# Recurrent stage of a fused eight-layer kernel: the next sequence's front begins three units sooner, with its store of keys and values; the stage's weights are asked for by the expert layer ahead of it

## The diff under test

The unit at which each part of the next front runs is taken from u + 3 in place of u, on VectorE, ScalarE, TensorE and GpSimd. The second sequence's moments, root and normalising therefore stand ahead of the first unit. The store of k and v is asked for after the spread of unit 11 in place of unit 13. The nine weight loads of the stage move to the sync queue of the expert layer before it, behind its last gate load, into buffers that live over both layers; to make room for these, that layer's running total lies in raw expert weights that are no longer read. Both layers are now wrapped in an outer clean-up.

```diff
@@ -1651,7 +1651,9 @@
         gate = sb("gate", [P, GATES, BANK])
         h = sb("h", [P, RING, BANK])
         h_parts = [sb("h_high", [P, RING, BANK], F32R), sb("h_low", [P, RING, BANK], F32R)]
-        part, total = sb("part", [P, BANK]), sb("total", [P, 2, BANK])
+        part = sb("part", [P, BANK])
+
+        total = raw.w1[:, 0:2, :]
 
         with nc.Block() as block:
 
@@ -1679,6 +1681,8 @@
                         wait_past(sp, gated, c * E + (e - GATES + 1))
                         src = gates_dram[e:e + 1, c * BANK:(c + 1) * BANK].broadcast_to([P, BANK])
                         sp.dma_start(gate[:, e % GATES, :], src).then_inc(gate_in[e % GATES], 16)
+                        if behind is not None and c == CHUNKS - 1 and e == E - 1:
+                            behind.load(sp)
                 if out_dram is not None:
                     store_chunk(CHUNKS - 1)
                     sp.wait_ge(stored, 16 * CHUNKS)
+class RecurrentWeights:
+
+
+    def __init__(self, core, ctx, w):
+        core.stage = "rec"
+        self.w = w
+        sb = lambda n, shape: core.sbuf(ctx, n, shape)
+        self.wq, self.wk, self.wv, self.wg, self.wo = (sb(n, [P, D]) for n in ("wq", "wk", "wv", "wg", "wo"))
+        self.g1, self.g2 = sb("g1", [16, D]), sb("g2", [16, D])
+        self.g_bias, self.norm = sb("g_bias", [P, 1]), sb("norm", [P, 1])
+        self.w_in = core.sem("w_in")
+
+    def load(self, sp):
+
+        for tile, source in ((self.wq, "q"), (self.wk, "k"), (self.wv, "v"), (self.wg, "g"), (self.wo, "o"),
+                             (self.g1, "g1"), (self.g2, "g2"), (self.g_bias, "g_bias")):
+            sp.dma_start(tile[:], self.w[source]).then_inc(self.w_in, 16)
+        sp.dma_start(self.norm[:], self.w["norm"].rearrange("(o v) -> o v", o=1).broadcast_to([16, 8])).then_inc(
+            self.w_in, 16)
+
     y_turned, y_copied, out_done, added = s_("y_turned"), s_("y_copied"), s_("out_done"), s_("added")
+
+    AHEAD = 3
...
 
-                for tile, source in ((wq, "q"), (wk, "k"), (wv, "v"), (wg, "g"), (wo, "o"), (g1, "g1"), (g2, "g2"),
-                                     (g_bias, "g_bias")):
-                    sp.dma_start(tile[:], w[source]).then_inc(w_in, 16)
-                sp.dma_start(norm[:], w["norm"].rearrange("(o v) -> o v", o=1).broadcast_to([H, DH])).then_inc(w_in, 16)
                 store(0)
                 for u in range(ALL):
                     b, i = u // UNITS, u % UNITS
                     if i == 0:
                         sp.wait_ge(stored, (b + 1) * 32)
                     spread(u)
-                    if i == 13 and b + 1 < B:
+                    if i == 11 and b + 1 < B:
                         store(b + 1)
                     if u == UNITS:
                         ahead.load_small(sp)
@@ -2147,16 +2169,20 @@
             @block.gpsimd
             def _(pool):
                 pool.memset(gather[:], 0.0).then_inc(filled, 1)
-                ln.rstd_of(pool, 0)
+                for b in range(2):
+                    if b:
+                        pool.wait_ge(front.normed, TILES)
+                    ln.rstd_of(pool, b)
                 for u in range(ALL):
                     r, slot = u % SPREADS, u % PRODUCTS
                     pool.wait_ge(spread_in[r], 48 * (u // SPREADS + 1))
                     wait_past(pool, scanned, u - PRODUCTS + 1)
                     pool.tensor_tensor(kv[:, slot, :], k_p[:, r, :], v_p[:, r, :], ALU.mult).then_inc(outer, 1)
-                    if u % UNITS == 0 and u // UNITS + 1 < B:
-
-                        wait_past(pool, front.normed, u // UNITS * TILES + TILES)
-                        ln.rstd_of(pool, u // UNITS + 1)
+                    b, i = (u + AHEAD) // UNITS + 1, (u + AHEAD) % UNITS
+                    if i == 0 and b < B:
+
+                        pool.wait_ge(front.normed, b * TILES)
+                        ln.rstd_of(pool, b)
@@ -2269,12 +2295,14 @@
                     rest_q(0, c)
                 gate(0, 1)
                 gate(0, 2)
+                ln.moments_of(dve, 1)
                 dve.tensor_scalar(wo_normed[:], wo[:], norm[:], None, ALU.mult).then_inc(made, 1)
                 dve.wait_ge(made, 2)
                 for s in range(PAIRS):
                     dve.tensor_copy(gather[:, s, 2 * DH * s:2 * DH * (s + 1)], same[:]).then_inc(made, 1)
+                normalise(1)
                 for u in range(ALL + 12):
-                    b, i = u // UNITS + 1, u % UNITS
+                    b, i = (u + AHEAD) // UNITS + 1, (u + AHEAD) % UNITS
                     if u < ALL:
                         scan(u)
                     if 1 <= u <= ALL:
@@ -2285,6 +2313,7 @@
                             tail(n, part)
                     if b < B:
                         if i == 0:
+
                             ln.moments_of(dve, b)
                         if i == 2:
                             normalise(b)
@@ -2382,7 +2411,7 @@
-                    b, i = u // UNITS + 1, u % UNITS
+                    b, i = (u + AHEAD) // UNITS + 1, (u + AHEAD) % UNITS
                     if u + 2 < ALL:
...
                 for u in range(ALL + 12):
-                    b, i = u // UNITS + 1, u % UNITS
+                    b, i = (u + AHEAD) // UNITS + 1, (u + AHEAD) % UNITS
                     if u + 2 < ALL:
...
                 stage(core, w, raw)
-                mixture_layer(core, name, raw, out_dram)
+                mixture_layer(core, name, raw, out_dram, behind)
+
+        def last_layers():
+
+            with ExitStack() as ctx:
+                rec = RecurrentWeights(core, ctx, recurrent)
+                with nc.cleanup_on_exit():
+                    with_experts("mix1", kernel_attention_stage, linear, None, rec)
+                with nc.cleanup_on_exit():
+                    with_experts("mix2", recurrent_stage, rec, out)
...
-            lambda: with_experts("mix1", kernel_attention_stage, linear),
-            lambda: with_experts("mix2", recurrent_stage, recurrent, out),
+            last_layers,
```

More of the change, by code:

```diff
@@ L1604, in load, with mixture_layer @@
             self.load_group(sp, g)
-def mixture_layer(core, name, raw, out_dram=None):
+def mixture_layer(core, name, raw, out_dram=None, behind=None):
     nc, x, bank = core.nc, core.x, core.bank
@@ L2057, in recurrent_stage @@
     s_ = core.sem
-    H, DH, RANK, PAIRS, UNITS = 16, 8, 16, 8, 16
+    H, DH, PAIRS, UNITS = 16, 8, 8, 16
     NORM, GATE_SCALE, Q_SCALE = 1e-5, 1.0 / 16.0, float(DH) ** -0.5
@@ L2062, in recurrent_stage @@
     DECAY, TAIL, QUERY, GATHERED, FRONT = 0, 1, 2, 4, 6
-    w_in, filled, made, folded, fold_copied = s_("w_in"), s_("filled"), s_("made"), s_("folded"), s_("fold_copied")
+    w_in, filled, made, folded, fold_copied = w.w_in, s_("filled"), s_("made"), s_("folded"), s_("fold_copied")
     projected, q_rest, silu_ready = s_("projected"), s_("q_rest"), s_("silu_ready")
@@ L2087, in recurrent_stage @@
         ln = front.ln
-        wq, wk, wv, wg, wo = (sb(n, [P, D]) for n in ("wq", "wk", "wv", "wg", "wo"))
-        g1, g2, fold_g, wo_normed = sb("g1", [RANK, D]), sb("g2", [RANK, D]), sb("fold_g", [P, D]), sb("wo_normed", [P, D])
-        g_bias, norm = sb("g_bias", [P, 1]), sb("norm", [P, 1])
+        wq, wk, wv, wg, wo, g1, g2, g_bias, norm = w.wq, w.wk, w.wv, w.wg, w.wo, w.g1, w.g2, w.g_bias, w.norm
+        fold_g, wo_normed = sb("fold_g", [P, D]), sb("wo_normed", [P, D])
         pick = sb("pick", [P, PAIRS * P], F32R)
@@ L2534, in program, with with_experts @@
                      "g_bias": a["L1_attn_b_bg2"], "norm": a["L1_attn_b_g_norm_w"]}
-        def with_experts(name, stage, w, out_dram=None):
+        def with_experts(name, stage, w, out_dram=None, behind=None):
             with ExitStack() as ctx:
```

## What the kernel has to compute

```python
q = (x @ Wq).reshape(Bb, Ll, H, D)
k = (x @ Wk).reshape(Bb, Ll, H, D)
v = (x @ Wv).reshape(Bb, Ll, H, D)
gk = jax.nn.log_sigmoid(x @ Wg1 @ Wg2 + bg2).reshape(Bb, Ll, H, D) / GLN

def step(S, inp):
    q_t, k_t, v_t, gk_t = inp
    S = jnp.exp(gk_t)[..., None] * S + k_t[..., None] * v_t[..., None, :]
    o_t = jnp.einsum('bhdv,bhd->bhv', S, q_t) * SCALE
    return (S, o_t)
...
o = o * jax.lax.rsqrt(jnp.mean(o * o, axis=-1, keepdims=True) + EPS) * g_norm_w
...
g = x @ Wg
o = o * (g * jax.nn.sigmoid(g))
o = o @ Wo
```

## The kernel as it stood

| what | value |
|---|---|
| median of 3 runs | 3088.03 us (3082.84 to 3094.2) |
| the profiled execution | 3090.26 us |
| its span | 3088.5 us |
| mean granted TensorE clock | 0.937 of full speed |
| busy: TensorE / VectorE / ScalarE / GpSimd | 2786.4 / 2411.3 / 2183.8 / 284.1 us |
| recurrent stage: first weight load issued | 2385.75 us from the start |
| recurrent stage: first and last kv product of GpSimd start | 2414.11 and 2658.23 us |

### Profiler output for the unedited kernel

The page is one execution under the profiler, slowest core; times in us unless marked ns, Lnnn a source line. Parts: engine busy times, 40 slices in busy tenths (PEclk is TensorE's granted clock), DMA queues, the critical chain, the costliest instruction groups (busy, mean ns, idle before and its releaser), DMA issues. The chain is left out here.

```text
span 3088.5 us, 52577 instructions
## 1 busy us (share of the span) xinstructions
PE 2786.4 (90%) x19478; PEld 1587.9 (51%) x19478; DVE 2411.3 (78%) x3684; ACT 2183.8 (71%) x3837; POOL 284.1 (9%) x462
## 2 busy tenths in 40 slices
PE   6869999869999999968999989999998776799999
PEld 4644444423333333353444456778886444578887
DVE  6678999499999999757999554587776777777776
ACT  2357888659999999964888823288886544378887
POOL 1030000110000000030000020100000333300000
PEclk9968999879999999986999989899999888799999
DMA  1043220040100001033221030021111555211111
GB/s 30 0 130 69 43 36 10 6 113 22 22 22 19 17 21 22 2 104 74 43 43 22 2 84 1 1 49 47 47 46 39 150 156 162 78 45 54 54 49 48
DMA packets 96489, 153.02 MB, mean 50 GB/s; under 512 B 16080, under 2 KB 40688, under 8 KB 96240
## 3 DMA queue, kind: packets, MB, share of 16 engines
q1 hardware_dynamic: 96240, 149.74, 19.0%
HBM read 119.29 MB, written 29.62 MB: 48 GB/s over the span
## 5 line engine op out<-in xcount | busy, mean ns | idle before, releaser
L842 DVE TENSOR_REDUCE nested_a_halves<-banks 128x2 f32<-128x1024 f32 x512 | 613.2, 1222 | 75.4 <-PE banks L934 72.3
L889 ACT ACTIVATE nested_a_p<-banks 128x512 f32<-128x512 f32 x1024 | 552.9, 598 | 116.0 <-PE banks L964 93.6
L842 DVE TENSOR_REDUCE wide_a_halves<-banks 128x2 f32<-128x1024 f32 x512 | 593.9, 1218 | 33.5 <-PE banks L934 32.4
L889 ACT ACTIVATE wide_a_p<-banks 128x512 f32<-128x512 f32 x1024 | 553.9, 598 | 45.0 <-PE banks L964 33.6
L1789 DVE TENSOR_TENSOR mix_e_h_low<-mix_e_h,mix_e_h_high 128x512 fp32r<-128x512 f32 x512 | 351.0, 690 | 175.8 <-ACT mix_e_h_high L1918 168.5
L1933 ACT ACTIVATE mix_e_h<-banks,mix_b_folded 128x512 f32<-128x512 f32 x512 | 353.3, 690 | 109.6 <-PE banks L1995 109.3
L977 PE MATMUL banks<-nested_a_p,nested_values 128*32 128x256 f32 x4096 | 329.3, 400 | 0.0
L977 PE MATMUL banks<-wide_a_p,wide_values 128*32 128x256 f32 x4096 | 321.3, 391 | 0.0
L1918 ACT ACTIVATE mix_e_h_high<-mix_e_h 128x512 fp32r<-128x512 f32 x512 | 319.7, 625 | 0.0
L934 PE MATMUL banks<-nested_k_stack,nested_q_stack 48*128 48x512 f32 x1024 | 274.1, 530 | 40.8 <-DMA nested_q_stack<-nested_q_parts 21.3
L964 PE MATMUL banks<-nested_q_stack,nested_k_stack 50*128 50x512 f32 x1024 | 253.1, 424 | 11.3 <-ACT nested_a_p L889 10.2
(11 more groups left out here) (350 smaller groups left out, 3942.2 us busy)
## 6 DMA issues: line engine op xcount, KB each, us to landing
mix_e_gate<-mix_gates_t SPq DMA_DIRECT2D x128, 256.0 KB, 3.1
rec_k_p<-rec_k_rows SPq DMA_DIRECT2D x64, 256.0 KB
rec_v_p<-rec_v_rows SPq DMA_DIRECT2D x128, 128.0 KB
nested_q_stack<-nested_q_parts SPq DMA_DIRECT2D x96, 128.0 KB
nested_q_parts<-nested_q_cut SPq DMA_DIRECT2D x16, 512.0 KB
nested_k_parts<-nested_k_cut SPq DMA_DIRECT2D x16, 512.0 KB
nested_k_stack<-nested_k_parts SPq DMA_DIRECT2D x32, 256.0 KB
mix_raw_w<-L_ffn_w_t SPq DMA_DIRECT2D x16, 512.0 KB, 8.9
```

Of the source, the lines that this page charges most:

```text
L842: dve.tensor_reduce(halves[:, half, i, 2 * a:2 * a + 2], bank[:, at:at + 2, :], AX, ALU.max).then_inc(maxed, 1)
L889: act.activation(p[:, kt % 4, j, :], bank[:, ST + n % RING, :], ACT.Exp, scale=scale).then_inc(probs, 1)
```

## Timing with the edit

The kernel now needs 0.53% less time.

| | before | after |
|---|---|---|
| median | 3085.37 us (20 runs, 3073.36 to 3096.74) | 3067.73 us (20 runs, 3059.4 to 3085.64) |
| ratio | | 0.9947, 95% interval 0.9932 to 0.9963 |
| span of the profiled execution | 3088.5 us | 3065.0 us |
| first moments of the recurrent stage to first moments of the expert layer behind it | 298.6 us | 272.8 us |
| ScalarE's busy time in that stretch | 127.23 us | 121.77 us |

The kernel is 0.5% faster: 17.6 us by the medians, 11 to 21 us by the interval of the ratio (0.0037 to 0.0068 of 3085). The stage is 25.8 us shorter in the two traces; the difference between these two figures is taken up under the repeated runs.

What follows compares the result with a forecast made beforehand. The prediction took VectorE to pace the recurrent loop, its idle time lying mostly at three seams. 6.5 x 3 = 19.5 us there, plus 2.8 at the start, less 3, made 19 us: 3069 us, within 3056 to 3083.

Steps and rivals of the forecast that it cites:

- The loop is paced by VectorE, and what can be won is its idle time: Recurrent stage: VectorE's scan and state read pace each unit; its idle time, mostly at three sequence seams, can be won.
- The queue has one unit more in hand, 3 us a seam: Sync queue at each seam: earlier front and store leave one unit more in hand, counted as 3 us a seam.
- The decay is ready before TensorE asks, 3.5 us a seam: At each seam the next sequence's decay is ready before TensorE asks for it, winning 3.5 us a seam.
- The handover of the moments stays: At each seam GpSimd's wait for the moments stays; some 3.4 us of its root and product reach the scan.
- The start wins 2.8 us, and the second front's moments cost what they free: Stage start: normalising begins 2.8 us sooner; second front's moments and normalising take about as much there as they free later.
- 3 us off for gates and tails meeting and the clean-up: Gate and tail parts share units on VectorE; the outer clean-up adds about 1 us; 3 us taken off in all.

Runs made afterwards that it cites:

- the repeated runs: Whole change, and its front with weights loaded in the stage, rerun unedited against the kernel before: 3067.36 us, ratio 0.9925, and 3076.01 us, ratio 0.9954.

## Afterwards

### Why the prediction was right

The forecast was 3069 us, within 3056 to 3083, as a sum of 19.5 us at the seams between sequences, 2.8 us at the start of the stage and 3 us off for collisions and an outer clean-up. The measured median was 3067.73 us against 3085.37 before, ratio 0.9947 (0.9932 to 0.9963).

**Main cause.** The kernel got faster because VectorE loses less at the three seams of the recurrent stage: from the scan of unit 13 to that of unit 18 it took 30.9 us before and 23.2 after at the first, 30.0 and 23.2 at the second, 25.2 and 14.7 at the third, 25.0 us together of the 25.8 us by which the stage is shorter (298.6 to 272.8). With the front three units and its store two units earlier, the weights loaded in the stage as before, the stage took 274.9 us and the kernel 3061.24 us; with only the weights early it took 294.9 and 3087.73 us.

**"The loop is paced by VectorE, and what can be won is its idle time":** right. Of the 25.0 us at the seams 22.7 are VectorE's idle time, which fell from 31.1 to 8.4 us. GpSimd's idle time is another matter: with the whole change but the store of k and v put back behind unit 13, GpSimd's waits for spreads fell from 72.4 to 23.0 us and the stage stayed at 272.2 us.

**"The queue has one unit more in hand, 3 us a seam":** the right wait, but this is the term of the sum that was sized too small. Between the scans of units 13 and 18 VectorE's waits for a product fell by 12.5 us over the three seams, 4.2 us each, as the whole stall went (4.3 us at the first seam) and not a part of it. In the kernel before with the stores of sequences 2 to 4 left out, the stretch from unit 13 to 14 fell from 6.8 to 3.1 us and the stage by 11.4 us, about 3.8 us a seam: the stall was the store's. With the store put back behind unit 13 and the front early, the stage stayed at 272.2 us: beside the early front the store's own two units won nothing.

**"The decay is ready before TensorE asks, 3.5 us a seam":** right in size. VectorE's waits for the root at the three seams fell from 10.2 us to nothing, 3.4 us each. The chain in the trace before: the rest of the decay left VectorE at 2469.5 us, ScalarE's copy had waited 6.04 us for it, a silu with its table load came between, and the root came at 2477.79 us. The term is not all the decay's: with the later stores left out and the front at its old units, the first seam's wait for the root was already down from 3.9 to 1.6 us.

**"The handover of the moments stays":** right. VectorE waits 3.44 us behind 2.4 us of moments in both kernels, before the scan of unit 17 in the old order and before that of unit 14 in the new one. That is why the stretch from unit 16 to 17 fell so far, from 14.5 to 4.8 us (handover, moments and the root's wait of 3.9 us left it), while the stretch from 13 to 14 rose only from 6.8 to 7.6 us (the stall of 4.3 us left it as the handover came).

**What the sum left out:** the third seam, behind which no front follows. It gave 10.5 us, the most of the three: beside its idle time (7.9 to 0.8 us) VectorE has 3.4 us less to do there, as the last parts for q and the decay now lie ahead of unit 13 and nothing comes in for them. So the seams gave 25.0 us, 8.3 each, in place of 19.5 and 6.5.

**"The start wins 2.8 us, and the second front's moments cost what they free":** the first half held, the second did not. The normalising began 4.9 us behind the moments in place of 7.5, 2.6 us earlier, and with the early weights alone the scan of unit 1 came 2.1 us earlier. With the whole change it came only 0.7 us earlier: the second front ahead of the loop cost 1.4 us more than it freed.

**"3 us off for gates and tails meeting and the clean-up":** the meeting is there. Over the stage VectorE's waits for ScalarE's q and decay rose from 4.1 to 13.3 us, while those for its third gate step fell from 7.2 to 2.9. What it cost is not settled: the units between the seams (1 to 13, 18 to 29, 34 to 45, 50 to 63) changed by -0.3, +0.8, -1.5 and +1.2 us in the first trace, 0.2 us in all, and by 2.6 us in all in the second trace of the same kernel. The forecast's 1 us for the clean-up shows in no trace: from the linear attention to the end, less the recurrent stage, the kernel took 1004.1 us before and 1002.4 after.

So in the stage the forecast, 19.3 us, was 6.5 us short by the first pair of traces (25.8 us) and 2.3 us by the second trace of the whole change (21.6 us). In the time it was 1.3 us off, 3067.73 against 3069 us, but it had started from a median of 3088.03 us where 20 runs gave 3085.37. The time's medians also carry the scatter of the stages in front: their end came between 1776 and 1803 us in eight traces of identical work, with the granted clock between 0.95 and 0.93. Run again, the whole change gave a ratio of 0.9925 (0.9901 to 0.995), 23 us. That the total was met so closely is partly luck.

### What to carry to other kernels

Where work for the next item is woven into the loop of the current one, look at the item boundary on the pacing engine, start to start of its main operation, and not at the idle time of the engines that feed it: here GpSimd still waited 10 us at a seam and it cost nothing that shows. Moving a hand-over that runs through another engine did not make it cheaper here: VectorE waited 3.44 us for it before the scan of unit 17 in the old order and before that of unit 14 in the new one. A DMA queue that is blocked on a store holds back all loads behind it; here the cure was to have the stored data ready earlier, and asking for the store two units sooner on top of that only made GpSimd wait longer for its inputs (72.4 us in place of 23.0) at the same stage time.

### What the runs showed of the hardware

VectorE's instructions get longer when GpSimd multiplies at the same time. Normalising the second sequence ahead of the loop ran beside three products of GpSimd (2419.91 to 2423.64 us) and took 5.04 us for eight tiles; the first sequence's took 2.14 us with GpSimd idle. VectorE with the whole change:

```profile
2394.56 2.14 DVE L2196 TENSOR_SCALAR rec_h<-x_resident,rec_ln_moments,rec_ln_rstd 128x128 f32<-128x128 f32 x8 [1.60 <-POOL rec_ln_rstd L135]
...
2419.97 5.04 DVE L2196 TENSOR_SCALAR rec_h<-x_resident,rec_ln_moments,rec_ln_rstd 128x128 f32<-128x128 f32 x8 [1.47 <-POOL rec_ln_rstd L135]
```

The second trace of the same kernel has 2.14 and 5.04 us again. Scans show it too: in the kernel before, the 24 scans beside which no product ran took 1.21 to 1.29 us each, the 40 that overlapped one 1.21 to 2.34 us. The slower normalising is 2.9 us of the 5.2 us by which the scan of unit 0 came later, at 35.3 us behind the first moments in place of 30.1. The Trainium skill, "SBUF — State Buffer", section "Who interferes with whom", has VectorE and GpSimd share one pair of ports as an exclusive lock, which an instruction of VectorE in a two-port mode or one of GpSimd holds to its end; the rows agree in that VectorE lost 2.9 us beside products that took 3.73 us, but the profile does not show which port was held.
